# Second batch of an attention-plus-FFN layer: pair weights cast in the q stage, chunk copies in the other half, sine sums in one set, last column first

### Which function is being tuned?

```
xn = layernorm(x)
q, k, v = xn @ Wq + bq, xn @ Wk + bk, xn @ Wv + bv       # 16 heads of 64
qf, kf, vf = rfft over the 2048 tokens                    # 1025 frequencies
idx = top 64 frequencies of each head by mean |qf|
score = sum(real(qf[idx]) * real(kf[idx])) / 8 ; attn = softmax(score)
of = mean of qf over the frequencies, in all 1025 places
of[idx] = attn * real(vf[idx])
att = irfft(of) @ Wo + bo
g, u = xn @ wg.T / 127, xn @ wu.T / 127
out = x + att + (silu(g) * u) @ wd.T / 127
```

### Which lines change?

1. In batch 1 the pair weights 0 to 3 are cast from `wp_in` straight to `wp_s` (DRAM to DRAM) on GpSimd's queue, one in every second q step, and the kqv steps of batch 1 load these four from `wp_s`. The pair weights 4 to 7 are cast on load and stored by ScalarE's queue as before; a load waits for a store only for 6 and 7.
2. Batch 1 casts its odd gate/up chunks in half A and in half B, and stores them in half B.
3. The sine sums: instead of two sets of 8 matmuls with 16 stationary columns, one set with 48 (the values twice, and a part with the sign changed for the even frequencies); ScalarE writes four pieces to make the 48 columns, and evicts the two results from rows 0 to 15 and 32 to 47 in one step.
4. The three products of each pair in the time stage go in the order 2, 0, 1: the single column of token 1024 first.

```diff
-        put(32, ("soft", b), ("sines", b, 0))
-        put(33, ("sines", b, 1))
+        put(32, ("soft", b), ("sines", b))
...
-                put(36 + (3 * p + i) // 2, ("time", b, p, i))
+                put(36 + (3 * p + i) // 2, ("time", b, p, (2, 0, 1)[i]))
...
     def casts(b, half, hc):
-        return b == 0 or (b, half, hc % 2) == (1, 0, 1)
+        return b == 0 or (b, hc % 2) == (1, 1)
     def copied(b, half, hc):
-        return (b, half, hc % 2) in ((0, 1, 0), (1, 0, 1))
+        return (b, half, hc % 2) in ((0, 1, 0), (1, 1, 1))
...
-            elif k == "down" and s[1:] == (0, 0, 1, 0, 0):
+            elif k == "down" and s[2:] == (0, 1, 0, 0):
                 for hc in range(3):
-                    cast_gu(0, 1, hc)
+                    cast_gu(s[1], 1, hc)
...
+            elif k == "q" and s[1] == 1 and s[2] % 2 == 0:
+                p = s[2] // 2
+                if p:
+                    e.wait_ge(T.sem, T.at((("q", 1, s[2] - 1), "im")))
+                e.dma_start(out=wp_s[p], in_=wp_in[p]).then_inc(C["wpc%d" % p].sem, C["wpc%d" % p].tick(p))
...
                             e.wait_ge(T.sem, T.at(("kqv", b, w - 2)))
-                            if b == 1:
+                            if b == 1 and w >= 6:
                                 e.wait_ge(C["wps%d" % (w % 2)].sem, C["wps%d" % (w % 2)].at(w - 2))
-                        e.dma_start(out=wp[w % 2], in_=(wp_s if b >= 2 else wp_in)[w]).then_inc(
+                        if b == 1 and w < 4:
+                            e.wait_ge(C["wpc%d" % w].sem, C["wpc%d" % w].at(w))
+                        e.dma_start(out=wp[w % 2], in_=(wp_s if b >= 2 or b == 1 and w < 4 else wp_in)[w]).then_inc(
...
                 for t in range(8):
-                    lhs = um_f[:, t, :] if part == 0 or t >= 4 else um_n[:, t, :]
-                    m = e.matmul(bank[w][0:16, :], lhs, sit[:, t, :], start=(t == 0), stop=(t == 7))
+                    m = e.matmul(bank[w][0:48, :], um2[:, t, :], sit[:, t, :], start=(t == 0), stop=(t == 7))
...
-                e.copy(um_f, v)
-                e.mul(um_n, v[:, 0:4, :], -1.0).then_inc(A.sem, A.tick((s, "um")))
+                e.copy(um2[:, :, 0:16], v)
+                e.copy(um2[:, :, 16:32], v)
+                e.mul(um2[:, 0:4, 32:48], v[:, 0:4, :], -1.0)
+                e.copy(um2[:, 4:8, 32:48], v[:, 4:8, :]).then_inc(A.sem, A.tick((s, "um")))
...
-                if b == 1:
+                if b == 1 and p >= 4:
                     c = C["wps%d" % (p % 2)]
                     e.wait_ge(C["wp%d" % (p % 2)].sem, C["wp%d" % (p % 2)].at(("wp", b, p)))
                     e.dma_start(out=wp_s[p], in_=wp[p % 2]).then_inc(c.sem, c.tick(p))
```

More of the change, by code:

```diff
@@ L307, in build_program @@
     z_t = stg[0:16, 11146:11146 + 128].bitcast(F32)
-    um_f = bv(stg, 22560, 128).rearrange("p (g h) -> p g h", g=8)
-    um_n = bv(stg, 22816, 64).rearrange("p (g h) -> p g h", g=4)
-    st_t = stg[0:8, 11474:11474 + 256].bitcast(F32)
+    um2 = bv(stg, 22560, 384).rearrange("p (g h) -> p g h", g=8)
+    st_t = stg[0:8, 11666:11666 + 256].bitcast(F32)
     mv = [sm[:, 4 * i:4 * i + 2] for i in range(4)]
@@ L456, in stored @@
                 e.wait_ge(c.sem, c.at(old))
-        if not casts(b, half, hc) and b == 1:
+        if not casts(b, half, hc) and b <= 2:
             c = C["gst%d" % (hc % 4)]
-            e.wait_ge(c.sem, c.at((1, 0, hc) if hc % 2 else (0, 1, hc)))
+            e.wait_ge(c.sem, c.at((1, 1, hc) if hc % 2 else (0, 1, hc)))
     @block.sync
@@ L655, in _ @@
                 if p >= 3:
-                    e.wait_ge(T.sem, T.at(("time", b, p - 3, 2)))
+                    e.wait_ge(T.sem, T.at(("time", b, p - 3, 1)))
                 e.indirect_dma_start(out=cosr[p % 3], out_offset=None, in_=c_crow[:, :],
@@ L828, in _ @@
             elif k == "sines":
[L829 to L832, removed]
+                b = s[1]
+                e.wait_ge(C["sit"].sem, C["sit"].at(("soft", b)))
+                e.wait_ge(A.sem, A.at((("index", b), "um")))
                 w = free(e, s, 0)
                 for t in range(8):
-                    lhs = um_f[:, t, :] if part == 0 or t >= 4 else um_n[:, t, :]
-                    m = e.matmul(bank[w][0:16, :], lhs, sit[:, t, :], start=(t == 0), stop=(t == 7))
+                    m = e.matmul(bank[w][0:48, :], um2[:, t, :], sit[:, t, :], start=(t == 0), stop=(t == 7))
                 m.then_inc(T.sem, T.tick(s))
@@ L848, in _ @@
                 b, p, i = s[1:]
-                if i == 0:
+                if i == 2:
                     e.wait_ge(C["cos%d" % (p % 3)].sem, C["cos%d" % (p % 3)].at(("rowsof", b, p)))
@@ L1229, in _ @@
             elif k == "sines":
-                b, part = s[1:]
                 e.wait_ge(T.sem, T.at(s))
[L1232 to L1237, removed]
+                for o, i, r in ((slice(0, 512), slice(0, 512), slice(0, 16)), (slice(513, 1024), slice(1, 512), slice(32, 48))):
+                    e.copy(odd_a[0:16, o], bank[bk(s)][r, i])
+                    m = e.mul(odd_b[0:16, o], bank[bk(s)][r, i], -2.0 / (SC * SC))
+                m.then_inc(A.sem, A.tick(s))
             elif k == "time" and s[3] == 0:
@@ L1259 @@
           "xs0", "xs1", "xs2", "xs3", "xs4", "xs5", "xs6", "xs7", "xo0", "xo1", "xo2", "xo3", "xo4", "xo5", "xo6", "xo7",
-          "sit", "wq0", "wq1", "wq2", "wq3", "wq4", "wq5", "wq6", "wq7", "wo", "brow", "row0", "row1", "row2", "row3", "row4", "sel0", "sel1", "sel2", "wp0", "wp1", "wps0", "wps1",
+          "sit", "wq0", "wq1", "wq2", "wq3", "wq4", "wq5", "wq6", "wq7", "wo", "brow", "row0", "row1", "row2", "row3", "row4", "sel0", "sel1", "sel2", "wp0", "wp1", "wps0", "wps1", "wpc0", "wpc1", "wpc2", "wpc3",
           "cos0", "cos1", "cos2"])
```

### What did one profiled run look like?

The page is one execution under the profiler, slowest core; times in us unless marked ns, Lnnn a source line. Parts: engine busy times, 40 slices in busy tenths (PEclk is TensorE's granted clock), DMA queues, the critical chain, the costliest instruction groups (busy, mean ns, idle before and its releaser), DMA issues.

```text
span 2808.1 us, 37336 instructions; the slowest of 8 cores (2793.4 to 2808.1 us)
## 1 busy us (share of the span) xinstructions
PE 2705.8 (96%) x13296; PEld 1224.3 (44%) x13296; DVE 944.8 (34%) x1561; ACT 627.3 (22%) x1004; POOL 223.1 (8%) x469
## 2 busy tenths in 40 slices
PE   2999999999999799999999999999999999999999
PEld 1444444444444344444444444444444444444443
DVE  6363212333437021233343713133344462212212
ACT  4332300222142220022214232012212423101100
POOL 3002100210000110011000020001100011000000
PEclk9999999999999999999999999999999999999999
DMA  6868655675523864643552152553455133362245
GB/s 166 127 102 157 150 158 173 169 173 191 158 73 94 207 198 141 196 136 130 179 168 71 67 186 93 199 176 129 161 169 145 41 133 135 122 222 80 75 143 173
DMA packets 129945, 404.87 MB, mean 144 GB/s; under 512 B 15579, under 2 KB 15708, under 8 KB 128934
## 3 DMA queue, kind: packets, MB, share of 16 engines
q1 hardware_dynamic: 78350, 250.79, 27.5%
q0 software_dynamic: 23760, 90.85, 16.9%
q10 hardware_dynamic: 27656, 60.84, 5.8%
HBM read 402.81 MB, written 67.12 MB: 167 GB/s over the span
## 4 chain that ended last, share of the span: by engine, by line
PE 89%; DMA 6%; DVE 2%; issue 1%; POOL 0%; ACT 0%; DVEq 0%; POOLq 0%; SPq 0%; ACTq 0%
PE bank L761 43%; PE bank L778 22%; PE bank L716 8%; PE bank L685 4%; PE bank L794 4%; DMA xf<-wp 2%; DMA wd_t<-wd_s 2%; PE bank L820 2%; DMA wp_s<-xf 1%; PE bank L672 1%; PE bank L782 1%; PE bank L796 1%; PE bank L699 1%; DMA xf<-wp_s 1%; PE bank L863 1%
## 5 line engine op out<-in xcount | busy, mean ns | idle before, releaser
L761 PE MATMUL bank<-xnT,gu_t 128*128 128x512 bf16 x6144 | 1348.8, 379 | 0.0
L761 PEld LDWEIGHTS bank<-xnT,gu_t 128*128 128x128 bf16 x6144 | 595.9, 98 | 712.6 <-issue 9.5
L778 PE MATMUL bank<-wd_t,hreg 128*128 128x512 bf16 x3072 | 690.2, 379 | 3.7 <-DMA wd_t<-wd_s 3.4
L1073 DVE TENSOR_TENSOR hreg<-silu_t,bank 128x512 bf16<-128x512 bf16 x384 | 260.8, 686 | 921.2 <-PE bank L761 659.6
L1197 ACT ACTIVATE silu_t<-bank 128x512 bf16<-128x512 f32 x384 | 223.0, 594 | 1002.6 <-PE bank L761 998.1
L778 PEld LDWEIGHTS bank<-wd_t,hreg 128*128 128x128 bf16 x3072 | 289.5, 98 | 357.9 <-issue 33.1
L1081 DVE TENSOR_TENSOR stg<-stg,bank 128x512 f32<-128x512 f32 x128 | 82.3, 684 | 515.0 <-PE bank L796 515.0
L716 PE MATMUL bank<-wqet,hreg 128*128 128x512 bf16 x1024 | 226.9, 379 | 0.9 <-issue 0.9
L716 PEld LDWEIGHTS bank<-wqet,hreg 128*128 128x128 bf16 x1024 | 98.4, 98 | 115.5 <-issue 3.2
L1129 ACT ACTIVATE xf<-stg,sm 128x1024 bf16<-128x1024 f32 x64 | 79.4, 1243 | 281.5 <-POOL sm L582 281.4
L685 PE MATMUL bank<-gu_t,xf 128*128 128x512 bf16 x512 | 116.4, 383 | 6.3 <-DVE sm L927 6.1
(11 more groups left out here) (146 smaller groups left out, 1193.4 us busy)
## 6 DMA issues: line engine op xcount, KB each, us to landing
wd_t<-wd_s SPq DMA_DIRECT2D x192, 512.0 KB, 4.4
gu_t<-gu_s SPq DMA_DIRECT2D x132, 512.0 KB, 4.5
stg<-x SPq DMA_DIRECT2D x64, 512.0 KB, 4.3
stg<-x SPq DMA_DIRECT2D x128, 256.0 KB, 5.2
out<-stg ACTq DMA_DIRECT2D x128, 256.0 KB, 5.0
gu_t<-gu POOLq DMA_DIRECT2D x60, 512.0 KB, 7.9
xf<-wp POOLq DMA_DIRECT2D x16, 768.0 KB, 10.7
gu_s<-gu_t ACTq DMA_DIRECT2D x24, 512.0 KB, 3.9
```

Of the source, the lines that this page charges most:

```text
L761: m = e.matmul(bank[w][:, :], gus[place][:, i, c, :], xnT[:, c, half * 1024 + tq * 512:half * 1024 + tq * 512 + 512], start=(c == 0), stop ...
L778: m = e.matmul(bank[w][:, :], hT[:, 4 * j + h, t * 128:(t + 1) * 128], wds[place][:, h, :], start=(j == 0 and h == 0), stop=(j == 5 and h ...
L1073: e.tensor_mul(hT[:, hc, tq * 512:(tq + 1) * 512], silu[tq % 2], bank[bk(s, 1)][:, :]).then_inc(V.sem, V.tick(s))
```

### How long did it take before?

| | before |
|---|---|
| time, median of 3 runs | 2812.91 us (2812.82 to 3320.8) |
| profiled execution's own time | 2809.7 us |
| its span, slowest core (all cores) | 2808.1 us (2793.4 to 2808.1) |
| granted TensorE clock, by core | 0.995 to 0.997 |
| TensorE busy | 2705.8 us (96%) |
| VectorE, ScalarE, GpSimd busy | 944.8, 627.3, 223.1 us |
| mean DMA rate | 144 GB/s |

### Did it help?

Faster: a run takes 1.2% less time than it did.

| | before | after |
|---|---|---|
| time, median of 6 runs of each | 2816.58 us | 2780.08 us |
| ratio, with its 95% interval | | 0.9875 [0.9859, 0.989] |
| profiled execution's own time | 2809.7 us | 2781.43 us |
| its span, slowest core | 2808.1 us (core 5) | 2779.9 us (core 4) |
| its spans, mean of the eight cores | 2801.8 us | 2768.5 us |

The kernel is faster by 1.25%, about 35 us. The median stands over executions of which a few ran at a lower clock on one die; the ratio leaves those out.

The account below looks back on a forecast made before the run. TensorE, busy 96% of the span, was taken as the bound, so only its own work or waits count. Savings of 12.4 + 7.5 + 4.1 = 24.0 us (0.9%) gave 2789 us, range 2779 to 2802 us (8 in 10).

Parts of the forecast that it names:

- the largest term: Pair-weight loads of batch 1: two of TensorE's five waits (20.6 us) stay at 4.1 us each, so 12.4 us go.
- The sine sums: 64 matmuls become 32 in TensorE's own order: half of their 15.1 us, 7.5 us, goes in full.
- The column of token 1024: Attout's first matmul waits 6.5 us over four batches; 0.6 us a batch stays for a spare bank, 4.1 us go.
- What was to cost nothing: Four casts moved to the q stage should cost nothing; odd chunks' casts and stores in half B should be hidden.
- the way to a slower kernel that the prediction named: Half B of batch 1: 12 odd chunks cast late by 3.5 us each cost 42 us, about 2831 us; chance 5%.

### Why was the prediction right, and which of its terms was mis-sized?

The forecast was 2789 us, a gain of 24.0 us or 0.9%, as the sum of three terms; measured were 2780.08 us and a ratio of 0.9875 (about 35 us), and 33.3 us in the mean span of the cores. The direction and two of the terms held; the largest term was too small by nearly half. That the range (2779 to 2802 us) held as well is in part luck: the median lies 1 us inside it, and three of the six executions lie below it.

**The main cause of the gain** is that in batch 1 the loads of the pair weights no longer wait for stores out of their buffers. The stretch of batch 1 from the first transposition of its index step to the transposition of its scores, in which these loads fall, went from 102.6 to 80.5 us in the mean of the cores, by 22.1 of the 33.3 us. With the pair weights' old path put back alone the stretch took 97.8 us and the kernel 2799.34 us. With only the cast put back, and no stores of the first four weights, it took 83.8 us and the kernel 2782.17 us: the stores cost 14.0 us, the cast 3.3 us. The rows say why the store is what matters: store, load and use of a buffer took 5.5 + 10.3 + 1.9 = 17.7 us in the shortest round on the slowest core, while TensorE has 14.6 us of work between two uses of it. How much of the 14.0 us is the wait for the store, and how much its traffic, which also slowed the loads (10.4 against 8.7 us to landing), is not settled.

**The term that was mis-sized** is the one for these loads: of five waits of TensorE, 20.6 us, two were to stay at their mean of 4.1 us, so that 12.4 us go. The stretch gave 22.1 us. Two things are missing in the 12.4 us, and a third lies in both of them.

- The waits themselves: one long wait stayed, not two, since the stall at the seventh set of products gives the eighth weight time to come: on the profiled core it landed at 977.8 us, 3.5 us before its set. In the mean of the cores the waits of these sets fell from 21.4 to 5.3 us, by 16.1.
- The clock, which the sum left out: the same stretch also lost 6.0 us that were no waits (80.6 to 74.6 us). Behind a wait of 4.80 us TensorE ran at half clock (granted clock 0.50): 2.72 us for eight matmuls that take 1.46 us at full clock, and 4.46 instead of 3.62 us for the sixteen behind them. When 3.5 us of needless matmuls were put into the one long wait that was left, the eight matmuls behind it took 1.46 us, and the time from these eight to the transposition of the scores went from 15.9 to 14.1 us in the mean of the cores. So the price of the clock, 1.8 us, is shown for this one wait; that all of the 6.0 us are of this kind is read from the rows, and not tested by itself.
- Traffic: the forecast gave no gain to the chunks' stores leaving half A. With them left there the stretch took 83.1 instead of 80.5 us with the new path of the weights, and they account for 102.6 - 97.8 = 4.8 us with the old one, within a few microseconds. This share is part of the waits and slow matmuls above, and not a third sum beside them.

**The sine sums**, 32 matmuls instead of 64, were to save half of 15.1 us, 7.5 us; they take 7.6 us now. **The column of token 1024**, made first, was to save 4.1 us of a wait of 6.5 us, 0.6 us a batch staying for the eviction of a spare bank; the wait is now 2.4 us, four times 0.6, and it is for that eviction. Together these two forecast 11.6 us, and the stretches from the scores to attout gave 11.7 us. No run put these two back alone; that this gain is theirs is read from their own rows.

**What was to cost nothing** did: the DFT and q stage of batch 1, into which four casts moved, took 100.4 us before and after; the gate/up matmuls never waited in half B, and the rest of batch 1 behind attout took 381.0 us in both. So the way to a slower kernel that the prediction named, casts that come late in half B behind the norms of the next batch (2831 us), didn't happen.

The time is that of the slowest core, and this fell by 28.2 us in the profiled pair where the mean fell by 33.3. In the profile after, that core alone had waited 10.9 us for down weights, most of it in batch 0 (at most 3.6 us on the seven others, 3.4 us on the slowest core before); why is not known.

### What carries over to other kernels?

Where a buffer is loaded, used and stored back before its next load, the period is the sum of all three (here 17.7 us), to be held against the work that TensorE has in the meantime (14.6 us). A copy for later use can then be better made elsewhere, in a stage whose transfers nobody waits for, even at the price of reading the data twice. When a wait of TensorE is priced, read also the matmuls behind it: if they run at half clock, taking the wait away gives more than its length (here 16.1 us of waits and 6.0 us of other time, which the rows put down to slow matmuls). And a removed wait has a next in line: attout's wait for one engine turned into a shorter one for another, which the order of evictions in the spare banks told beforehand.

### What did the runs show of the hardware?

Added work can shorten a stage: with 16 matmuls more inside a wait, the granted clock over 20 us around it was 1.00 instead of 0.91, and the stage was 2.5 us shorter, 1.8 us of it by the clock. Not every wait lowers the clock: behind one of 2.66 us eight matmuls took 1.46 us, behind one of 4.80 us 2.72 us, at a granted clock of 0.50. A matmul with 48 stationary columns took as long as one with 16 (380 and 379 ns). The casts from DRAM to DRAM, four of them, each with a result of 768 KB, beside the q products, left no mark on TensorE: that stage took 100.4 us before and after.
